# A fused transformer layer on eight cores: shifted probabilities through DMA and ScalarE instead of TensorE, gate work between the score products, and a new order of scores, values and first loads

**Profiler page.** How to read it: one execution, slowest core, us unless ns; L and a number is a source line. 1 busy time by engine, 2 the same in 40 slices (tenths; PEclk the granted TensorE clock), 3 DMA queues, 4 the chain that set the end, 5 groups by cost and what they waited for, 6 DMA issues and landing times.

```text
span 79.4 us, 1366 instructions; the slowest of 8 cores (76.8 to 79.4 us)
## 1 busy us (share of the span) xinstructions
PE 69.5 (87%) x482; PEld 53.6 (67%) x482; DVE 53.5 (67%) x158; ACT 33.4 (42%) x63; POOL 41.9 (53%) x56
## 2 busy tenths in 40 slices
PE   4994296999999999999999999999999969899800
PEld 1330294787897687456948799689889947598500
DVE  1070607896604967999987459999978496889510
ACT  0615079992799998603423435000400415442200
POOL 2032316699049469399400899189999953400000
PEclk9999995557999999999999999999999999999999
DMA  1999999992620000000000000000000000000340
GB/s 14 229 194 262 317 303 323 315 315 87 126 50 14 12 0 0 4 0 0 8 0 0 0 0 0 0 8 0 0 0 4 0 0 0 0 8 0 121 148 0
DMA packets 5274, 5.69 MB, mean 72 GB/s; under 512 B 1161, under 2 KB 4370, under 8 KB 5266
## 3 DMA queue, kind: packets, MB, share of 16 engines
q1 hardware_dynamic: 4306, 4.54, 19.5%
q10 hardware_dynamic: 960, 1.05, 5.3%
HBM read 5.06 MB, written 0.52 MB: 70 GB/s over the span
## 4 chain that ended last, share of the span: by engine, by line
PE 23%; DVE 20%; POOL 18%; ACT 12%; issue 10%; DMA 10%; SPq 1%; POOLq 1%; DVEq 0%; ACTq 0%
POOL prod L364 11%; DMA circ_sb<-in_circ 10%; DVE prod L655 9%; PE pA L909 6%; ACT hT_hi L434 4%; PE pQ L909 4%; POOL xs L342 3%; ACT pA L440 2%; PE pQ L1052 2%; PE pS L850 2%; PE pQ L1065 2%; POOL prod L372 2%; DVE xhat L575 2%; ACT keys_back L414 2%; ACT pQ L463 1%
## 5 line engine op out<-in xcount | busy, mean ns | idle before, releaser
L364 POOL TENSOR_TENSOR prod<-probs,vals 128x512 f32<-128x512 f32 x8 | 8.8, 1122 | 7.2 <-DVE probs L683 7.2
L697 DVE TENSOR_TENSOR prod<-pS,vals 128x512 f32<-128x512 f32 x15 | 9.1, 679 | 0.0
L357 POOL TENSOR_TENSOR prod<-queriesT,keys_back 128x512 f32<-128x512 f32 (+1 forms) x6 | 7.1, 1197 | 3.0 <-ACT keys_back L414 3.0
L655 DVE TENSOR_TENSOR prod<-pQ,keys_own 128x512 f32<-128x512 f32 x14 | 8.5, 681 | 0.0
L567 DVE BATCH_NORM_STATS2 bn<-xs 128x6 f32<-128x256 f32 x12 | 4.3, 416 | 5.8 <-DMA xs<-in_x 5.8
L1009 PE MATMUL pQ<-circ_sb,prod 128*128 128x128 f32 x66 | 8.1, 275 | 0.0
L1009 PEld LDWEIGHTS pQ<-circ_sb,prod 128*128 128x128 f32 x66 | 7.4, 142 | 0.4 <-DVE prod L697 0.2
L357 POOL TENSOR_TENSOR prod<-queriesT,keys_own 128x512 f32<-128x512 f32 (+1 forms) x5 | 5.8, 1184 | 3.1 <-ACT queriesT L414 3.1
L599 DVE TENSOR_TENSOR hT_lo<-pA,hT_hi 128x512 fp32r<-128x512 f32 x6 | 4.1, 692 | 4.9 <-ACT pA L440 4.9
L312 POOL TENSOR_TENSOR vareps<-mv,lnc 128x2 f32<-128x2 f32 (+2 forms) x7 | 1.4, 206 | 10.1 <-DVE mv L570 10.1
L840 PE MATMUL pS<-warm_sb 128*128 128x512 bf16 x16 | 5.6, 528 | 1.2 <-DVE warm_sb L785 1.2
(11 more groups left out here) (145 smaller groups left out, 170.2 us busy)
## 6 DMA issues: line engine op xcount, KB each, us to landing
xs<-in_x SPq DMA_DIRECT2D x2, 512.0 KB, 10.2
wmodT_sb<-in_wmodT SPq DMA_DIRECT2D x1, 1024.0 KB, 12.5
xs<-in_x SPq DMA_DIRECT2D x2, 256.0 KB, 5.1
wmod_sb<-in_wmod ACTq DMA_DIRECT2D x1, 512.0 KB, 8.1
wqkv_sb<-in_wqkv ACTq DMA_DIRECT2D x2, 256.0 KB, 9.7
wqkv_sb<-in_wqkv SPq DMA_DIRECT2D x1, 256.0 KB, 10.4
wproj_sb<-in_wproj SPq DMA_DIRECT2D x1, 256.0 KB
wbase_sb<-in_wbase SPq DMA_DIRECT2D x1, 256.0 KB
```

Of the source, the lines that this page charges most:

```text
L357: ins = g_.tensor_tensor(dst[:, :, a:b], queriesT[:, :, h * PW + a:h * PW + b], keys, ALU.mult)
L364: g_.tensor_tensor(prod[h][k][:, :].rearrange("p (a d) -> p a d", d=DH), probs[h][:, k, :].unsqueeze(2).broadcast_to([P, PH, DH]), values_ ...
L655: v.tensor_tensor(prod[h][k][:, :].rearrange("p (a t) -> p a t", a=HALVES), pQ[:, :, h * PW:(h + 1) * PW], keys, ALU.mult).then_inc(qkv_do ...
L697: v.tensor_tensor(prod[h][k][:, :].rearrange("p (a d) -> p a d", d=DH), pr.unsqueeze(2).broadcast_to([P, PH, DH]), values_at(h, k), ALU.mult)\
```

**Old kernel.**

| | us |
|---|---|
| median of 2 runs | 82.15 (81.9 to 82.4) |
| the profiled execution | 81.21 |
| its span, slowest core (the others 76.8 to 78.6) | 79.4 |
| PE busy | 69.5 (87%) |
| DVE busy | 53.5 (67%) |
| POOL busy | 41.9 (53%) |
| ACT busy | 33.4 (42%) |

**Task.**

```python
h = _layernorm(x) * (1 + ca) + sa              # sa, ca, ga, sb, cb, gb = silu(c) @ wmod
qkv = (h @ W_qkv + b_qkv)                      # x: 2 x 2048 x 256, 16 heads of 16
attn = jnp.einsum('bhtd,bhsd->bhts', q, k) * scale
attn = jnp.where(mask[None, None], attn, -jnp.inf)   # fenwick mask
attn = jax.nn.softmax(attn, axis=-1)
out = jnp.einsum('bhts,bhsd->bhtd', attn, v)
x = x + ga * (out @ W_proj + b_proj)
h = _layernorm(x) * (1 + cb) + sb
x = x + gb * (base_out + shared_out + routed_out)    # 6 routed experts of rank 16, top 2
```

**Change tried.** The shift of the probabilities leaves TensorE: SyncE issues one SBUF to SBUF transfer per distance, into tiles that POOL has cleared, and ScalarE copies the result into PSUM in five parts. Two more score products, (1, 3) and (1, 7), go from DVE to POOL. The gate columns, their transposes and the copy of the gates come before or between the score products, and POOL scales the projection weights and makes the first residual bias ahead of its value products. TensorE forms the scores of each half in one stretch, with the values after them; DVE does both softmaxes before all but one of its value products. The identity is loaded before x, the clock-holding dummy matmuls move from the attention to the start (3 and 3, and 17 for 16 in the warm-up).

```diff
@@ -67,13 +67,16 @@
 V_ROUNDS = [(n, n + 4) for n in range(4)]
 P_ROUNDS = [(8, 10), (9, 11)]
 
-QK_P = [(0, 3), (0, 7), (1, 8), (0, 8), (0, 9), (0, 10), (0, 11), (1, 9), (1, 10), (1, 11)]
+QK_P = [(0, 3), (0, 7), (1, 3), (1, 7), (1, 8), (0, 8), (0, 9), (0, 10), (0, 11), (1, 9), (1, 10), (1, 11)]
 QK_V = [(h, k) for h in range(PARTS) for ks in V_ROUNDS for k in ks if (h, k) not in QK_P]
 
 PV_ORDER = [[0, 8, 1, 2, 3, 9, 4, 5, 6, 11, 7], [0, 8, 1, 2, 9, 3, 4, 5, 6, 11, 7]]
 PRESUMMED = [9, 10]
 PV_V = list(range(NV))
 PV_P = list(range(NV, ND))
+
+
+PROB_PARTS = [(0, 1, 4), (0, 4, NV), (1, 0, 1), (1, 1, 4), (1, 4, NV)]
 
 
 LN_SLOTS = [(BACK_SLOTS, PT), (BACK_SLOTS + PT, PT), (OWN, OWN), (0, OWN)]
@@ -81,8 +84,7 @@
 LNS = LN_FIRST + NPC
 SPLIT = [1, 0, 2]
 MC = 4 * HALVES
-WARM = 16
-HOLD = 6
+WARM = 17
 
 
 def build(nc, x, cT, wmod, wmodT, wqkv, bqkv, wproj, bproj, wbase, wdown, wup, rb, circ, sel, mask, maskrow, lower,
@@ -110,6 +112,7 @@
         prod = [[sb(f"prod{h}_{k}", [P, HALVES * PW]) for k in range(ND)] for h in range(PARTS)]
         scoresT = [sb(f"scoresT{h}", [P, 512]) for h in range(PARTS)]
         probs = [sb(f"probs{h}", [P, ND, PH]) for h in range(PARTS)]
+        pshift = [sb(f"pshift{h}", [P, NV - 1, PH]) for h in range(PARTS)]
         smax = [sb(f"smax{h}", [P, 2, PH]) for h in range(PARTS)]
         ssum = [sb(f"ssum{h}", [P, 2, PH]) for h in range(PARTS)]
         xb = xs[:, BACK_SLOTS:SLOTS, :]
@@ -186,9 +189,6 @@
         KEY_BANKS = pA[2:4]
         VALUE_BANKS = {OWNG: pS[::-1], 1: pA[0:2], 0: pA[0:2]}
 
-        pK = pS
-
-
         ld_x = [sem(f"ld_x{i}") for i in range(LN_FIRST)]
         ld_c, ld_mod, ld_modT, ld_ident, ld_bias = (sem(n) for n in (
             "ld_c", "ld_mod", "ld_modT", "ld_ident", "ld_bias"))
@@ -207,7 +207,8 @@
         qkv_done, qkp_done, scores_full, scoresT_done, stok_full = (sem(n) for n in (
             "qkv_done", "qkp_done", "scores_full", "scoresT_done", "stok_full"))
         ssub_done, exp_done, probs_done = (sem(n) for n in ("ssub_done", "exp_done", "probs_done"))
-        shifted, queries_done = sem("shifted"), sem("queries_done")
+        shifted = [{k: sem(f"shifted{h}_{k}") for k in range(1, NV)} for h in range(PARTS)]
+        probsP_done, queries_done = sem("probsP_done"), sem("queries_done")
         pvv_done, pvp_done, presum_done, attn_full, attnT_done = (sem(n) for n in (
             "pvv_done", "pvp_done", "presum_done", "attn_full", "attnT_done"))
         y_full, x1_done, h2_full, h2T_done, down_full = (sem(n) for n in (
@@ -222,6 +223,9 @@
 
         def keyq_bank(kind, m):
             return (KEY_BANKS if kind == "K" else pO)[m]
+
+        def prob_bank(h, k):
+            return pA[2] if k >= 4 else pS[h]
 
         def key_columns(h, k):
 
@@ -270,9 +274,9 @@
                 first, n = LN_SLOTS[i]
                 sp.dma_start(xs[:, first:first + n, :], x_v[:, first:first + n, :]).then_inc(ld_x[i], 16)
 
+            sp.dma_start(circ_sb[:, 0:P], circ[:, 0:P]).then_inc(ld_ident, 16)
             load_x(0)
             load_x(1)
-            sp.dma_start(circ_sb[:, 0:P], circ[:, 0:P]).then_inc(ld_ident, 16)
             sp.dma_start(bqkv_sb[:, :], bqkv).then_inc(ld_bias, 16)
             load_x(2)
             sp.dma_start(wqkv_sb[:, :, 2 * D:3 * D], wqkv_v[:, :, 2 * D:3 * D]).then_inc(ld_w[2], 16)
@@ -289,6 +293,12 @@
                              (rb_sb[:, :], rb.rearrange("(a n) -> a n", a=1).broadcast_to([P, E])),
                              (lower_sb[:, :, :], lower)):
                 sp.dma_start(dst, src).then_inc(ld_ffn, 16)
+            sp.wait_ge(const_done, 3 + PARTS + PARTS)
+            for h in range(PARTS):
+                sp.wait_ge(probs_done, h + 1)
+                for k in range(1, NV):
+                    sp.dma_start(pshift[h][0:P - SHIFT[k], k - 1, :], probs[h][SHIFT[k]:P, k, :])\
+                        .then_inc(shifted[h][k], 16)
             for i, (h, t, n) in enumerate(PIECES):
                 sp.wait_ge(out_done, i + 1)
                 sp.dma_start(out_v[:, h * PT + t:h * PT + t + n, :], out_sb[i][:, :, :]).then_inc(stored, 16)
@@ -376,7 +386,9 @@
             g_.memset(keys_own[:, :, 0:PAD], 0.0).then_inc(const_done, 1)
             for h in range(PARTS):
                 g_.memset(lora[h][:, :, NG:NG + 1], 1.0).then_inc(const_done, 1)
-            pool.wait_ge(const_done, 3 + PARTS)
+            for h in range(PARTS):
+                g_.memset(pshift[h][:, :, :], 0.0).then_inc(const_done, 1)
+            pool.wait_ge(const_done, 3 + PARTS + PARTS)
             own_norm(0)
             own_norm(1)
             weights_rest(SPLIT[0])
@@ -386,16 +398,16 @@
             other_norm(3)
             for h, k in QK_P:
                 qk_product(h, k)
+            pool.wait_ge(gates_done, 1)
+            pool.wait_ge(ld_scaled, 64)
+            scale(wproj_sb[:, :, :], HALVES, 0)
+            gated_bias()
+            residual_bias(0)
             pv_products(0, PV_P[:3])
             presum(0)
             pv_products(0, PV_P[3:])
             pv_products(1, PV_P[:3])
-            pool.wait_ge(gates_done, 1)
-            pool.wait_ge(ld_scaled, 64)
-            scale(wproj_sb[:, :, :], HALVES, 0)
             presum(1)
-            gated_bias()
-            residual_bias(0)
             pv_products(1, PV_P[3:])
             residual_bias(1)
             second_norm(0)
@@ -479,6 +491,23 @@
             def exponentials(h):
                 act.wait_ge(ssub_done, h + 1)
                 s.activation(probs[h][:, :, :], probs[h][:, :, :], ACT.Exp, scale=SCALE).then_inc(exp_done, 1)
+
+            def probs_out(part):
+
+
+                h, first, last = PROB_PARTS[part]
+                if first == 0:
+                    act.wait_ge(probs_done, h + 1)
+                    src = probs[h][:, 0:last, :]
+                else:
+                    for k in range(first, last):
+                        act.wait_ge(shifted[h][k], 16)
+                    src = pshift[h][:, first - 1:last - 1, :]
+                act.wait_ge(ssub_done, h + 1)
+                if h == 1 and last == NV:
+                    act.wait_ge(pvv_done, NV)
+                s.activation(prob_bank(h, first)[:, first * PH:last * PH].rearrange("p (k g) -> p k g", g=PH), src,
+                             ACT.Copy).then_inc(probsP_done, 1)
 
             def attention_out(i):
                 act.wait_ge(attn_full, i + 1)
@@ -528,15 +557,20 @@
             hT_whole(0)
             values_out(2, 1)
             keys_out(0)
+            gates_out()
+            scores_out(0)
             values_out(1, 1)
-            scores_out(0)
+            exponentials(0)
+            scores_out(1)
             values_out(1, 0)
-            exponentials(0)
+            exponentials(1)
             values_out(0, 0)
-            scores_out(1)
+            probs_out(0)
             values_out(0, 1)
-            exponentials(1)
-            gates_out()
+            probs_out(1)
+            probs_out(2)
+            probs_out(3)
+            probs_out(4)
             attention_out(0)
             attention_out(1)
             attention_out(2)
@@ -685,15 +719,15 @@
                     .then_inc(probs_done, 1)
 
             def pv_products(h, ks):
+                dve.wait_ge(val_read, value_fills(h, 0))
                 for k in ks:
-                    if h == 0 and k == 0:
+                    if (h, k) == (0, 0):
                         dve.wait_ge(probs_done, 1)
-                        dve.wait_ge(val_read, value_fills(0, 0))
                         pr = probs[0][:, 0, :]
                     else:
-                        dve.wait_ge(shifted, h + 1)
-                        dve.wait_ge(val_read, value_fills(h, 0))
-                        pr = pK[h][:, k * PH:(k + 1) * PH]
+                        part = [i for i, (half, _, last) in enumerate(PROB_PARTS) if half == h and max(k, 1) < last][0]
+                        dve.wait_ge(probsP_done, part + 1)
+                        pr = prob_bank(h, k)[:, k * PH:(k + 1) * PH]
                     v.tensor_tensor(prod[h][k][:, :].rearrange("p (a d) -> p a d", d=DH),
                                     pr.unsqueeze(2).broadcast_to([P, PH, DH]), values_at(h, k), ALU.mult)\
                         .then_inc(pvv_done, 1)
@@ -794,22 +828,20 @@
             negated_means(2)
             hT_rest(2)
             stats_slots(3)
-            modulation_sums(0, 3)
             normalise_slots(3)
+            modulation_sums(0, MC)
             hT_rest(1)
-            modulation_sums(3, MC)
-            qk_products(0, 0, 2)
+            gate_columns()
+            qk_products(0, 0, 4)
             hT_rest(0)
-            qk_products(0, 2, NV)
+            qk_products(0, 4, NV)
             qk_products(1, 0, NV)
-            gate_columns()
             softmax_front(0)
             softmax_back(0)
             pv_products(0, PV_V[:1])
             softmax_front(1)
-            pv_products(0, PV_V[1:4])
```

(38 more changed lines are left out.)

**After the run.** The kernel now needs 11.4% more time.

The changed kernel takes 91.33 us (median of 11 runs, 90.24 to 96.08) against 82.12 us for the kernel before (10 runs): the ratio is 1.114, 95% interval 1.103 to 1.125. All eight cores are slower, 83.0 to 89.3 us against 76.8 to 79.4 us. In some executions the cores of one die run at a lower clock, which the ratios leave out and the medians do not.

What follows compares the result with a forecast made beforehand. DVE and POOL were taken to set the pace by turns. The first residual was to move from 59.6 to about 55.5 with the tail unchanged: 82.15 - 4.1 = 78.0 us, range 76.2 to 80.4.

Steps and rivals of the forecast that it cites:

- The gate columns fall into DVE's earlier waits: Between scores and first softmax: gate columns (estimated 1.3 us) leave DVE's path, part of 2.5 us removed with two score products.
- The identity first and the dummy matmuls shorten the slow stretch, 0.5 us: At the start: both should shorten the stretch where the granted clock averaged 0.82; only 0.5 us counted.
- The first softmax starts 2.5 to 3 us sooner: On DVE, after the scores: the start was 40.1 us, to move about 2.5 to 3 us earlier.
- POOL's scaling and bias fit into its hole: Three POOL operations of 1.2 us or less each fit its 5.29 us idle time, so POOL no longer holds the residual.
- The second softmax comes 6 us sooner and DVE's value products end at 55.4: On DVE: second softmax some 6 us sooner, value products nearly without a gap, ending near 55.4 instead of 59.0.
- Little of the shift by DMA is exposed: Seven issues per half at about 0.42 us, 5.6 us from probabilities to last block, mostly hidden behind DVE's other half.
- The rival named as the strongest: Shift transfers issued at 1.8 us each: DVE's products end near 61.5, kernel about 84.7 us; slower by over 2% given 0.05.

**Why the prediction was wrong.**

The forecast was 78.0 us, with 76.2 to 80.4 as range; measured were 91.3 us against 82.1.

**The main cause.** Two parts of the change that looked like side matters made the kernel slower. First, the gate columns (six DVE steps, five of them on 2 to 4 elements per partition) moved on DVE from a place where POOL was idle to one where POOL runs its score products. With their operands in SBUF they waited for POOL's operation under way, one after the other: 5.0 us in the mean of the cores for 1.3 before, 0.16 us steps grown to up to 1.33. Four score products and the last hT_lo (the low part of the transposed tokens, which TensorE needs for the last keys) stood behind them, TensorE waited, its granted clock fell from 1.00 to about half, and the scores came late. With nothing but a wait added on POOL, so that it stood still during the gate columns, they took 1.30 us on all cores and the kernel 85.7 us for 91.3. Second, the identity loaded ahead of x: the first piece of x was read by DVE at 6.9 us for 4.3 and ScalarE started on the transposed tokens (hT_hi) at 16.2 us for 11.8. With the loads alone put back the kernel took 87.5 us; the load order alone, put into the kernel before, made that one 3.2% slower (85.0 for 82.1 us). With both undone the kernel took 84.0 us (82.1 to 84.9) beside 82.4 us for the kernel before, so by the medians the two explain 7.3 of the 9.2 us lost; in the profiled execution seven of the eight cores were then as fast as before (77.4 to 79.1 us for 76.8 to 79.4).

**The gate columns fall into DVE's earlier waits: the step that failed first.** The sum took their price, 1.3 us, off at the old place, where POOL did nothing, and counted nothing for them at the new place, beside a busy POOL; there they took 5.0 us. The Trainium skill, in "SBUF — State Buffer", section "Who interferes with whom", has the rule: a DVE instruction with two SBUF inputs contends with a GpSimd (POOL) instruction that reads SBUF, and one in a two-port mode contends with GpSimd; whoever issues first holds the shared ports for the whole instruction and the other blocks. On trn2 tensor_reduce never takes part. The trace agrees: the steps grew to 0.57 to 1.33 us beside POOL operations of 0.75 to 1.3 us, and the first value product (probabilities and values in SBUF), which POOL's now preceded by 0.03 us, from 0.69 to 1.58 us, while the score products, which read the queries from PSUM, kept 0.68 us, and the softmax's sums took 0.81 to 0.88 us for 0.81 to 0.85.

**The identity first and the dummy matmuls shorten the slow stretch, 0.5 us: the second step that failed.** The sign was wrong for the load order. The forecast put no price on the delay of x at all. In the kernel before the chain that ended last has the transfer of the identity near its start, 7.82 us on the slowest core, so an earlier identity looks like a gain. But the first piece of x then came 2.5 us later, and x, not the identity, ended the wait. TensorE stood idle from 7.8 to 11.3 us on the slowest core, and its granted clock was 0.50 from 12 to 18 us, so that the sixteen one-column products took 3.41 us for 1.85. With both causes undone and the dummy matmuls kept, the clock in that stretch was 0.87 in the mean of the cores (0.60 in the kernel before), but the first hT_hi came 0.8 us later than before and the own keys only 0.2 us sooner (18.7 for 18.9 us), so the 0.5 us was too much even then. No run took the dummy matmuls alone.

**The first softmax starts 2.5 to 3 us sooner.** This missed too. It started 8.3 us later, and with both causes undone it started at the same time as before (39.1 for 39.0 us), although DVE was free 1.7 us sooner. The sum followed DVE only. In the kernel before TensorE had the transposed scores ready at 38.9 us, 0.1 us before DVE came for them, so TensorE stood just behind DVE and left 0.1 us to be gained. With both causes undone it had them ready at 39.0 us, behind the gate transposes, POOL's ninth score product of twelve (seventh of ten before) and one block of values (two before), and DVE waited 2.73 us for them on core 3.

**POOL's scaling and bias fit into its hole.** They fit, and POOL no longer holds the residual; but the hole was also what let DVE's softmax run at full speed. With both causes undone the first normalisation took 1.17 us for 0.56 on six of the eight cores; with POOL's work put back between its value products it took 0.56 us on all, and the kernel 82.6 us for 84.0 (overlapping ranges, so the size is open).

**The second softmax comes 6 us sooner and DVE's value products end at 55.4.** With both causes undone the second probabilities were ready 0.5 us sooner (50.3 for 50.8 us), and fifteen value products of about 0.6 us stood behind them instead of twelve. The products ended at 60.0 us for 57.9 (means of the cores; the forecast's 55.4 was for 59.0 on the slowest). Doing both softmaxes ahead of the products delayed three of them for little.

**Little of the shift by DMA is exposed: right as far as the loss goes, short in its size.** The second half's issues took 0.57 to 0.90 us each for the 0.42 forecast. On four of the eight cores the last transfers landed 1.8 to 2.0 us behind their issue, the last block reached ScalarE 6.5 us after its probabilities and not 5.6, and DVE, busy with other products, waited 0.2 us for it. On the other four, the slowest among them, the last landings took 2.5 to 3.7 us and the last issue 1.3 to 1.7 us; there ScalarE got the block 7.3 to 7.7 us after its probabilities, and DVE waited 0.95 to 1.35 us. With TensorE shifting the probabilities again, as before, the kernel took 91.29 us, the same. The rival named as the strongest, issues of 1.8 us each, did not come.

What stays open: why the identity's 64 KB in front cost x 2.5 us. In the trace of the changed kernel its own 512-byte packets took 0.03 us each and were over by 2.3 to 2.8 us on every core. The 2 KB packets of x behind them took 0.15 to 0.28 us each in the mean of a core, for 0.12 to 0.16 before, and ended at 5.4 to 7.1 us for 3.1 to 4.4. So the slow ones are the packets of x, and what slows them was not tried. Nor was the effect of the five modulation sums that DVE now makes earlier, or the shift on TensorE with both causes undone: there the late last block held DVE for 1.54 us on the slowest core, and for 1.88 us on the slowest core when POOL's scaling and bias were put back as well.

**What to carry to other kernels.**

A price read from a row holds for its neighbours: before moving a DVE operation with all operands in SBUF, look at what POOL does at the new place, and the other way round when filling a hole of POOL; a POOL that waits 2 us on purpose can be the cheaper one. The chain shows only the wait that ended last; before speeding up what ended it, look for the transfer or engine that would have ended it just behind, and at what the new order does to that one. Sum a stage by every engine that feeds its first operation, not by the one that was busiest.

**What the runs showed of the hardware.**

Steps of DVE on 2 to 4 elements per partition cost 0.16 us alone and up to 1.33 us beside POOL, so a chain of five small ones cost as much as seven full score products. How much depends on how the two engines fall in step: in one execution of the changed kernel the whole chain took 4.3 us on five cores and 6.0 to 6.3 on three, and with the loads alone put back 2.2 us on five cores. With both causes undone a step of 0.19 us on 32 elements took 2.26 us on one core, until the POOL operation under way and two more, which followed without a pause, were over. Which engine starts first decides who pays: with DVE 0.05 us ahead its value product took 0.69 us and POOL's 1.57, with POOL 0.03 us ahead POOL's took 1.06 us and DVE's 1.58, on every core. RECIPROCAL (0.35 us) and TENSOR_REDUCE from SBUF (at most 0.88 us for 0.85) were not slowed beside POOL.

TensorE's idle time cost twice: on core 1 of the changed kernel 4.0 us of waiting for the last hT_lo was followed by a stretch at a granted clock of 0.52, in which the first 32 score matmuls took 3.64 us. With POOL waiting for the gate columns the same 32 took 1.93 us at a granted clock of 1.00. With the loads alone put back, the two cores whose gate columns took 6.2 us had spans of 84.5 and 84.7 us and the five with 2.2 us had 77.4 to 79.6.
